# A windowed-attention block on eight cores: turned probabilities stored dense, values weighted in 64-row tiles, the value bias folded into the projection bias

## The chip, the cores and the metric

The kernel runs on the 8 cores of one Trainium2 chip (two dies of four cores). Each core takes 2 of the 16 images and works alone; nothing is exchanged between cores. The metric is the device time in microseconds (us) of the slowest core. PE is TensorE (its matmuls; PEld are its weight loads), DVE is VectorE, ACT is ScalarE, POOL is GpSimd, SP is SyncE, which only issues transfers here.

## The reference

One shifted-window transformer block (window 7, shift 3, 6 heads of 32 channels, 192 channels, hidden size 768) on 16 images of 56 by 56:

```
xn   = layernorm(x) * g1 + b1, rolled by -3, cut into windows of N = 49 tokens
q, k, v = xn @ qkv_w.T + qkv_b            # v's part of qkv_b is the value bias
attn = softmax(q * 32**-0.5 @ k.T + relative_bias + mask)
out  = (attn @ v) @ proj_w.T + proj_b, rolled back
x    = x + out
x    = x + gelu(layernorm2(x) @ fc1_w.T + fc1_b) @ fc2_w.T + fc2_b
```

The rows of a softmax sum to 1, so attn @ (v + bias) = attn @ v + bias.

## The kernel before, in words

A core works through 8 bands (`s` = 0 to 7, called pairs in the code): one row of 8 windows in each of its two images, T = 392 tokens an image. Each fp32 operand of a product is split into a high and a low fp16 half, and a product is three matmuls (hi times hi, hi times lo, lo times hi). `par` is the image, `g` one of 4 couples of neighbouring windows (`b` = 0, 1), `NP` = 64 the rows that a window of 49 tokens takes in a tile that holds a couple, so that a couple lies on rows 0 to 112 (`PROBS`).

The steps around the change, for each band:

- `normalise` (POOL) writes the probabilities. `turn_probs` (PE, 8 steps: 2 images by 4 couples) turns one couple, three matmuls with an identity, into one bank of PSUM.
- `probs_hi` (ACT) and `probs_lo` (DVE) evict that bank as high and low halves. The tile they write, `turned`, has 98 columns a head: window 0's 49 rows fill columns 0 to 48 and window 1's columns 49 to 97, the rest was cleared to zero once, at the start. So each writes two blocks of 64 rows, with one instruction each.
- `attend` (PE, 8 steps) multiplies by the values. A step is 18 matmuls: 6 heads by 3 products, on 113 rows, 32 columns of weights, 98 columns moving. Heads 0 to 3 stand side by side on four groups of 32 columns of the array, heads 4 and 5 on two.
- `attended_hi` (ACT), `attended_lo` (DVE) evict the result with the value bias added, `project` (PE, 20 matmuls) multiplies by the projection. `shortcut` (POOL) adds the projection bias to the residual tile `xs` before, and `projected` (DVE) adds the product to it.

`values`, `scores`, `hidden` (fc1), `contract` (fc2), the activations (`activate`) and the layer norms of other bands are interleaved with them. The order of all steps on each engine is fixed when the kernel is built: `plan()` is a list scheduler over the table `STEPS` (engine, number of steps, length in ns, rank), `NEEDS` (what must be done) and the 8 banks of PSUM. Each engine then runs its steps in that order and waits on semaphores. On PE each matmul comes with its own weight load, so a matmul is two instructions.

## Time and profile before

| | |
|---|---|
| device time, median of 2 runs | 452.02 us (450.74 to 453.31) |
| the profiled execution: its time; span of its slowest core (core 3) | 451.58 us; 449.8 us |
| spans of the 8 cores | 444.5 to 449.8 us |
| busy, of the span: PE, DVE, ACT, POOL | 85%, 78%, 67%, 62% |
| mean granted TensorE clock, core 3 | 0.920 |
| instructions: PE matmuls and weight loads, DVE, ACT, POOL | 4720 and 4720, 926, 639, 349 |

The span runs from the first to the last instruction of a core; the profile's pages show the slowest core. Busy time of PE is the time in which at least one matmul runs; matmuls on different groups of rows or columns of the array overlap, and each carries about 0.2 us until its result has landed, so a short burst looks longer than the time it keeps the next one waiting.

### The profile page before, as it was taken

What the parts mean: (1) busy time and instruction counts of PE and PEld (TensorE: products, weight loads), DVE (VectorE), ACT (ScalarE), POOL (GpSimd) and SP (SyncE); (2) the same over time, 40 slices, a digit from 0 to 9 for tenths busy, and PEclk for the clock granted to TensorE, in tenths of its full rate; (3) what the DMA queues carried; (4) which work ended last, traced back from release to release, by engine and by line L of the source; (5) the groups of instructions that cost most, each with busy time, mean ns of one, the idle gap of its engine ahead of it and who ended that gap; (6) DMA issues with size and microseconds to landing.
All of it is one profiled execution on the core that took longest, in us unless ns stands there. A gap on an engine that the chain in (4) does not pass through costs nothing.

```text
span 449.8 us, 12721 instructions; the slowest of 8 cores (444.5 to 449.8 us)
## 1 busy us (share of the span) xinstructions
PE 384.4 (85%) x4720; PEld 239.9 (53%) x4720; DVE 352.2 (78%) x926; ACT 301.1 (67%) x639; POOL 280.4 (62%) x349
## 2 busy tenths in 40 slices
PE   5996289396989799897989889898989898899996
PEld 2756256363556456563566446563665556565543
DVE  4499999989589968999489968997599948981701
ACT  0345383587847985596946985697847897489491
POOL 5986920847877685665857575676437298337671
PEclk9696599578899999897999999998989999999999
DMA  7941000100010300120010200020000300001011
GB/s 197 316 141 56 1 2 2 55 1 0 4 54 2 107 5 3 55 79 30 3 56 2 107 3 4 1 95 15 3 4 0 109 1 4 1 13 44 1 54 55
DMA packets 5515, 18.97 MB, mean 42 GB/s; under 512 B 704, under 2 KB 2112, under 8 KB 5456
## 3 DMA queue, kind: packets, MB, share of 16 engines
q1 hardware_dynamic: 4496, 14.15, 9.5%
q10 hardware_dynamic: 960, 4.02, 3.0%
q8 instruction: 39, 0.64, 0.6%
q14 instruction: 20, 0.16, 0.1%
HBM read 13.35 MB, written 4.82 MB: 40 GB/s over the span
## 4 chain that ended last, share of the span: by engine, by line
DVE 37%; PE 32%; ACT 11%; issue 10%; POOL 7%; DMA 2%; ACTq 0%; SPq 0%; DVEq 0%; POOLq 0%
PE ps L563 11%; DVE turned L1067 7%; PE ps L787 6%; DVE q_heads L1152 5%; PE ps L559 5%; ACT gelu L931 4%; ACT h_hi L931 4%; POOL h_lo L1308 3%; DVE row_sum L1193 3%; DVE logits L1174 3%; DVE stats L1034 2%; DVE row_max L1185 2%; PE ps L613 2%; DMA stage_b<-in_w_b 2%; PE ps L571 2%
## 5 line engine op out<-in xcount | busy, mean ns | idle before, releaser
L1308 POOL TENSOR_TENSOR h_lo<-gelu,h_hi 128x392 f16<-128x392 f32 x96 | 89.1, 935 | 58.0 <-ACT h_hi L931 56.5
L1067 DVE TENSOR_TENSOR turned<-ps,turned 64x294 f16<-64x294 f32 x128 | 59.0, 461 | 30.5 <-ACT turned L853 28.5
L931 ACT ACTIVATE gelu<-ps,bias 128x392 f32<-128x392 f32 x96 | 60.4, 630 | 21.0 <-PE ps L563 20.9
L1259 POOL TENSOR_TENSOR rstd<-var,power_sb 98x4 f32<-98x4 f32 (+1 forms) x24 | 30.1, 1253 | 59.2 <-DVE less L1045 59.0
L931 ACT ACTIVATE h_hi<-ps,bias 128x392 f16<-128x392 f32 x96 | 60.9, 634 | 0.0
L853 ACT CAST turned<-ps 64x294 f16<-64x294 f32 x128 | 51.7, 404 | 11.3 <-PE ps L709 9.6
L1315 POOL TENSOR_TENSOR logits<-logits,row_max 128x392 f32<-128x392 f32 x48 | 40.3, 858 | 23.2 <-DVE row_max L1185 23.0
L787 PE MATMUL ps<-h_hi,w_hi 128*128 128x392 f16 (+1 forms) x192 | 49.0, 338 | 1.1 <-POOL h_lo L1308 0.8
L1324 POOL TENSOR_TENSOR probs<-expd,row_inv 128x392 f32<-128x392 f32 x48 | 39.6, 844 | 15.3 <-DVE row_inv L1198 12.3
L787 PE MATMUL ps<-h_lo,w_hi 128*128 128x392 f16 (+1 forms) x192 | 48.6, 335 | 0.0
L787 PE MATMUL ps<-h_hi,w_lo 128*128 128x392 f16 (+1 forms) x192 | 48.3, 333 | 0.0
L563 PE MATMUL ps<-x2a_hi,wa_hi 128*128 128x392 f16 x96 | 33.8, 352 | 14.6 <-DVE turned L1067 14.1
L1300 POOL TENSOR_TENSOR xs<-xs,vec 128x784 f32<-128x784 f32 (+1 forms) x32 | 37.6, 1186 | 1.1 <-DMA xs<-in_x_win 1.1
L709 PE MATMUL ps<-ident_sb,probs 113*128 113x113 f32 x192 | 26.2, 282 | 13.4 <-POOL probs L1324 12.6
L842 ACT ACTIVATE x_tok<-ps,shift,rstd 98x192 f32<-98x192 f32 x60 | 25.9, 514 | 15.4 <-POOL shift L1262 15.3
L1152 DVE TENSOR_SCALAR q_heads<-q_full,vec 128x784 f16<-128x784 f16 x48 | 35.5, 796 | 0.2
L563 PE MATMUL ps<-x,wb_hi 128*128 128x392 f16 x96 | 33.6, 350 | 0.0
L563 PE MATMUL ps<-x2a_lo,wa_hi 128*128 128x392 f16 x96 | 33.6, 350 | 0.0
L563 PE MATMUL ps<-x2a_hi,wa_lo 128*128 128x392 f16 x96 | 33.6, 350 | 0.0
L939 ACT ACTIVATE expd<-logits 128x392 f32<-128x392 f32 x48 | 23.6, 526 | 14.7 <-POOL logits L1315 14.4
L1281 POOL TENSOR_SCALAR xtok<-xtok,rstd,shift 98x192 f32<-98x192 f32 x60 | 31.2, 536 | 0.4
L673 PE MATMUL ps<-k_hi,q_heads 64*128 64x49 f16 x768 | 22.2, 188 | 10.0 <-DVE logits L1174 4.8
(147 smaller groups left out, 1031.3 us busy)
## 6 DMA issues: line engine op xcount, KB each, us to landing
xs<-in_x_win SPq DMA_DIRECT2D x8, 588.0 KB, 4.0
out_dram<-xs SPq DMA_DIRECT2D x7, 588.0 KB, 2.9
xtok<-in_x_tok ACTq DMA_DIRECT2D x6, 588.0 KB
xtok<-in_x_tok SPq DMA_DIRECT2D x2, 588.0 KB
score_bias<-in_mask SPq DMA_DIRECT2D x3, 392.0 KB, 10.4
out_dram<-xs SPq DMA_DIRECT2D x3, 196.0 KB, 1.9
stage<-in_w_fc SPq DMA_DIRECT2D x1, 576.0 KB, 15.2
stage_a<-in_w_a SPq DMA_DIRECT2D x1, 480.0 KB, 11.8
```

The source lines that it names most:

```text
L563: nc.tensor.matmul(d, w[rows, cols], a[rows], start=start, stop=stop))
L787: last = nc.tensor.matmul(dst[side(par) if part == 2 else slice(0, CA), 0:T], w2[:, cols], hh[par][:, j, :], start=j == 0 and n == 0, stop ...
L853: last = act.copy(pt_hi_sb[par][rows, g, :, b], by_head(bank("pt", i, u)[rows]))
L931: act.activation(tile, bank("f", i, m)[:, 0:T], ACT.Gelu, bias=bias[:, BF1 + j:BF1 + j + 1], scale=1.0 / W_SCALE).then_inc(done, 1)
L1067: last = dve.tensor_tensor(pt_lo_sb[par][rows, g, :, b], by_head(bank("pt", i, u)[rows]), pt_hi_sb[par][rows, g, :, b], ALU.subtract)
L1152: last = dve.tensor_scalar(q_heads[tile][:, :, :, half, 0:N].rearrange("p a w n -> p (a w) n"), q_full[tile][:, :, :].rearrange("p a (w n) ...
L1259: pool.tensor_tensor(rstd[0:TG, cols], var[0:TG, cols], power_sb[0:TG, cols], ALU.pow).then_inc(chain, 1)
L1281: pool.tensor_scalar(part, part, rstd1[0:TG, i:i + 1], shift1[0:TG, i:i + 1], ALU.mult, ALU.add).then_inc(norm1, 1)
L1300: return pool.tensor_tensor(x1, x1, vec[:, col:col + 1].unsqueeze(2).to_broadcast(list(x1.shape)), ALU.add)
L1308: pool.tensor_tensor(h_lo[par][:, j, :], gelu[:, i % HT, :], h_hi[par][:, j, :], ALU.subtract).then_inc(low_done, 1)
L1315: pool.tensor_tensor(rows, rows, row_max[:, n, :].unsqueeze(2) .to_broadcast([128, NW, N]), ALU.subtract).then_inc(s_shifted, 1)
L1324: pool.tensor_tensor(probs[:, par, p].rearrange("p g b n -> p (g b) n")[:, :, 0:N], expd[:, n % PH, :].rearrange("p (w n) -> p w n", n=N), ...
```

## The change

1. `turned` becomes two dense tiles an image, `pt_hi` and `pt_lo`, 49 columns a head; `probs_hi` and `probs_lo` evict a bank with one instruction of 113 rows by 294 columns.
2. `attend` multiplies each window by itself: rows 0 to 48 or 64 to 112, 32 columns of weights, 49 columns moving, each window of a couple into a bank of its own. Heads 4 and 5 are computed twice, so that all four groups of columns are filled. A step is 48 matmuls.
3. `attended_hi` and `attended_lo` evict the two banks with two copies of 128 by 392, without a bias. `project` takes the copy of heads 4 and 5 on rows 64 to 127 against a weight tile `wp_both`, which holds high halves above low ones; it remains 20 matmuls.
4. The value bias times the projection is worked out once (4 fp32 matmuls of one column, two small transfers for their weights) and added to the projection bias, `proj_bias`. The first `shortcut` waits for it.
5. The lengths of five steps in `STEPS` are changed, and so the planner gives another order on every engine. The ranks are as they were.

```diff
     "row_maxima": ("dve", 6, 480, -15855), "subtract_max": ("pool", 6, 800, -51124),
     "exponent": ("act", 6, 420, 35651), "row_sums": ("dve", 6, 480, -12611),
     "inverse_sums": ("dve", 6, 120, -28118), "normalise": ("pool", 6, 800, 68749),
-    "turn_probs": ("pe", 8, 290, -115417), "probs_hi": ("act", 8, 590, 56746),
-    "probs_lo": ("dve", 8, 750, 61206),
-    "attend": ("pe", 8, 500, 38556), "attended_hi": ("act", 2, 940, 31927),
-    "attended_lo": ("dve", 2, 1080, -2500),
+    "turn_probs": ("pe", 8, 290, -115417), "probs_hi": ("act", 8, 410, 56746),
+    "probs_lo": ("dve", 8, 470, 61206),
+    "attend": ("pe", 8, 300, 38556), "attended_hi": ("act", 2, 980, 31927),
+    "attended_lo": ("dve", 2, 1120, -2500),
     "project": ("pe", 2, 1700, -13943), "shortcut": ("pool", 2, 1200, 64315),
     "projected": ("dve", 3, 480, -46958),
...
-    "shortcut": lambda s, i: [("contracted", 2, s - X_TILES)],
+    "shortcut": lambda s, i: [("contracted", 2, s - X_TILES)] + [("biased", 2, 0)] * (s == 0),
     "projected": lambda s, i: [("project", i // 2, s), ("shortcut", i // 2, s)],
...
 
-        turned = [sb(f"turned{i}", [128, NPAIR * HEADS * 2 * N], f16) for i in range(4)]
-        pt_hi_sb, pt_lo_sb = ([t[:, :].rearrange("p (g h b n) -> p g h b n", h=HEADS, b=2, n=N)
-                               for t in part] for part in (turned[:2], turned[2:]))
-
-        oa_hi, oa_lo = ([sb(f"{n}{i}", [128, T], f16) for i in range(2)] for n in ("oa_hi", "oa_lo"))
-        o3 = [sb(f"o3_{i}", [128, T], f16) for i in range(2)]
+        pt_hi_sb, pt_lo_sb = ([sb(f"{n}{i}", [128, NPAIR, HEADS, N], f16) for i in range(2)]
+                              for n in ("pt_hi", "pt_lo"))
+        zeros = sb("zeros", [128, T], f16)
+
+
+        ob_hi, ob_lo = ([sb(f"{n}{i}", [128, 2, NPAIR, 2, N], f16) for i in range(2)]
+                        for n in ("ob_hi", "ob_lo"))
         stats2, mv2 = sb("stats2", [128, 2 * NPAIR, 6]), sb("mv2", [128, 2 * NPAIR, 2])
...
+                sp.dma_start(stage[:, NWT:NWT + CB], src[:, OPJ + CA:NWT]).then_inc(late_in, 16)
...
+            def value_bias_projected(dst):
+
+                pe.wait_ge(bias_ready, 1)
+                for n in range(2):
+                    cols = slice(OPJ + CA * n, OPJ + CA * n + 128)
+                    nc.tensor.matmul(dst[:, n:n + 1], stage_a[:, cols], bias[:, BVA:BVA + 1],
+                                     start=True, stop=False)
+                    nc.tensor.matmul(dst[:, n:n + 1], stage_b[0:CB, cols], bias[0:CB, BVB:BVB + 1],
+                                     start=False, stop=True)
+
             def warm_up(count):
 
...
-                        pe.wait_ge(late_in, 32)
+                        pe.wait_ge(late_in, 64)
+                        value_bias_projected(bank("s", first, t)[:, T + HT:])
                         biases(bank("s", first, t)[:, T:], OF1, HT, BETA2)
...
-                rows, cols = slice(0, NP + N), slice(TG * g, TG * g + TG)
-                for heads in (range(4), range(4, HEADS)):
+                for part, heads in enumerate(((0, 1, 2, 3), (4, 5, 4, 5))):
+                    cols = slice((NPAIR * part + g) * N, (NPAIR * part + g) * N + N)
                     for n, (v, pt) in enumerate(((hi, pt_hi_), (hi, pt_lo_), (lo, pt_hi_))):
-                        for h in heads:
-                            at = HD * h if h < 4 else CB * par + HD * (h - 4)
-                            last = nc.tensor.matmul(
-                                bank("o", 2 * par + h // 4, u)[at:at + HD, cols],
-                                v[rows, g, HD * h:HD * h + HD], pt[rows, g, h],
-                                start=n == 0, stop=n == 2, skip_group_check=True)
+                        for b in range(2):
+                            rows = slice(NP * b, NP * b + N)
+                            for at, h in enumerate(heads):
+                                last = nc.tensor.matmul(
+                                    bank("o", 2 * par + b, u)[HD * at:HD * at + HD, cols],
+                                    v[rows, g, HD * h:HD * h + HD], pt[rows, g, h],
+                                    start=n == 0, stop=n == 2, skip_group_check=True)
...
-                parts = ([a[par][:, :] for par in range(2)] for a in (oa_hi, oa_lo, o3))
+                (a_hi, b_hi), (a_lo, b_lo) = ([[a[par][:, part].rearrange("p g b n -> p (g b n)")
+                                                for par in range(2)] for part in range(2)]
+                                              for a in (ob_hi, ob_lo))
...
-                    for last in weights_still([bank("pj", par, u)[:, 0:T] for par in range(2)], *parts,
-                                              slice(OPJ, OPJ + CA)):
-                        last.then_inc(pj_full, 1)
+                    cols, dst = slice(OPJ, OPJ + CA), [bank("pj", par, u)[:, 0:T] for par in range(2)]
+                    for par in range(2):
+                        nc.tensor.matmul(dst[par], wa_hi[:, cols], a_hi[par], start=True, stop=False)
+                        nc.tensor.matmul(dst[par], wa_lo[:, cols], a_hi[par], start=False, stop=False)
+                        nc.tensor.matmul(dst[par], wa_hi[:, cols], a_lo[par], start=False, stop=False)
+                        nc.tensor.matmul(dst[par], wp_both[:, 0:CA], b_hi[par], start=False, stop=False)
+                    for par in range(2):
+                        nc.tensor.matmul(dst[par], wb_hi[side(par), cols], b_lo[par][side(par)],
+                                         start=False, stop=True).then_inc(pj_full, 1)
                 else:
                     wait_bank("pj", 2, u)
-                    weights_still_64(bank("pj", 2, u)[:, 0:T], *parts, OPJ + CA).then_inc(pj_full, 1)
+                    cols, dst = slice(OPJ + CA, OPJ + C), bank("pj", 2, u)[:, 0:T]
+                    for n, (w, a) in enumerate(((wa_hi[:, cols], a_hi), (wa_hi[:, cols], a_lo),
+                                                (wa_lo[:, cols], a_hi), (wp_both[:, CA:C], b_hi),
+                                                (wp_both[:, CA:C], b_lo))):
+                        for par in range(2):
+                            last = nc.tensor.matmul(dst[side(par)], w, a[par], start=n == 0, stop=n == 4)
+                    last.then_inc(pj_full, 1)
 
             def to_channels_2(u, i):
...
-                for b in range(2):
-                    rows = slice(NP * b, NP * b + NP)
-                    last = act.copy(pt_hi_sb[par][rows, g, :, b], by_head(bank("pt", i, u)[rows]))
-                last.then_inc(pt_hi, 1)
+                act.copy(pt_hi_sb[par][0:PROBS, g], by_head(bank("pt", i, u)[0:PROBS])
+                         ).then_inc(pt_hi, 1)
 
             def attended_hi(u, par):
 
                 act.wait_ge(o_full, 2 * u + par + 1)
                 wait(act, pj_full, 3 * u)
-                act.activation(oa_hi[par][:, :], bank("o", 2 * par, u)[:, 0:T], ID,
-                               bias=bias[:, BVA:BVA + 1]).then_inc(o_hi, 1)
-                rows = side(par)
-                act.activation(o3[par][rows, :], bank("o", 2 * par + 1, u)[rows, 0:T], ID,
-                               bias=bias[rows, BVB:BVB + 1]).then_inc(o_hi, 1)
+                for b in range(2):
+                    act.copy(ob_hi[par][:, :, :, b, :], by_part(bank("o", 2 * par + b, u))
+                             ).then_inc(o_hi, 1)
 
             def normed_hi_1(t, i):
...
                     weights_lo(hi, lo, stage, slice(OF1, OPJ), gain[:, 2 + part:3 + part])
-                    last = weights_lo(hi, lo, stage, slice(OPJ, NWT), W_SCALE)
-                last.then_inc(fc1_ready, 1)
+                weights_lo(wa_hi, wa_lo, stage_a, slice(OPJ, OPJ + C), W_SCALE)
+                dve.wait_ge(fc1_hi, 5)
+                dve.scalar_tensor_tensor(wp_both[CB:128, :], stage_b[CB:128, OPJ:OPJ + C], W_SCALE,
+                                         wb_hi[CB:128, OPJ:OPJ + C], ALU.mult, ALU.subtract
+                                         ).then_inc(fc1_ready, 1)
 
             def fc2_weights_lo():
...
+                dve.tensor_tensor(pt_lo_sb[par][0:PROBS, g], by_head(bank("pt", i, u)[0:PROBS]),
+                                  pt_hi_sb[par][0:PROBS, g], ALU.subtract).then_inc(pt_lo, 1)
+
+            def attended_lo(u, par):
+
                 for b in range(2):
-                    rows = slice(NP * b, NP * b + NP)
-                    last = dve.tensor_tensor(pt_lo_sb[par][rows, g, :, b],
-                                             by_head(bank("pt", i, u)[rows]),
-                                             pt_hi_sb[par][rows, g, :, b], ALU.subtract)
-                last.then_inc(pt_lo, 1)
-
-            def attended_lo(u, par):
-
-                dve.wait_ge(o_hi, 4 * u + 2 * par + 2)
-                rows, other = side(par), side(1 - par)
-                dve.scalar_tensor_tensor(oa_lo[par][:, :], bank("o", 2 * par, u)[:, 0:T],
-                                         bias[:, BVA:BVA + 1], oa_hi[par][:, :], ALU.add,
-                                         ALU.subtract).then_inc(o_lo, 1)
-                dve.scalar_tensor_tensor(o3[par][other, :], bank("o", 2 * par + 1, u)[rows, 0:T],
-                                         bias[rows, BVB:BVB + 1], o3[par][rows, :], ALU.add,
-                                         ALU.subtract).then_inc(o_lo, 1)
+                    dve.wait_ge(o_hi, 4 * u + 2 * par + b + 1)
+                    dve.tensor_tensor(ob_lo[par][:, :, :, b, :], by_part(bank("o", 2 * par + b, u)),
+                                      ob_hi[par][:, :, :, b, :], ALU.subtract).then_inc(o_lo, 1)
 
             def normalise_1(t, g):
...
+                    dve.scalar_tensor_tensor(proj_bias[:, :], bank("s", n, t)[:, T + HT:T + HT + 2],
+                                             1.0 / QKV_SCALE, vec[:, B_PROJ:B_PROJ + 2], ALU.mult,
+                                             ALU.add).then_inc(proj_bias_ready, 1)
...
-                for others in turned:
-
-                    pool.memset(others[:, :].bitcast(f32), 0.0).then_inc(zeros_ready, 1)
+                pool.memset(zeros[:, :].bitcast(f32), 0.0).then_inc(zeros_ready, 1)
...
-                add_bias(u, i, B_PROJ).then_inc(x_added, 1)
+                if u == 0 and i == 0:
+                    pool.wait_ge(proj_bias_ready, 1)
+                add_bias(u, i, proj_bias).then_inc(x_added, 1)
 
```

How the order moves. The early bands' work moves most; bands 5 and later keep nearly the order that they had. Three places.

PE, band 2, where the values are weighted (`attend`), the last row of the step ahead of it and the first of the step behind it. Before:

```order
L563 MATMUL ps<-xn_1,wb_lo 128x392
L731 MATMUL ps<-turned,v_hi 32x98 x8
L731 MATMUL ps<-turned,v_lo 32x98 x4
L731 MATMUL ps<-turned,v_hi 32x98 x4
L731 MATMUL ps<-turned,v_lo 32x98 x2
...
L559 MATMUL ps<-wa_hi,xna_hi 128x192
```

Those four rows of L731 are one step and stand eight times in a row: 144 matmuls. In the changed kernel:

```order
L580 MATMUL ps<-xn_1,wb_lo 64x392
L751 MATMUL ps<-pt_hi,v_hi 32x49 x8
L751 MATMUL ps<-pt_lo,v_hi 32x49 x8
L751 MATMUL ps<-pt_hi,v_lo 32x49 x8
...
L568 MATMUL ps<-wa_hi,xna_hi 128x192
```

The three rows of L751 are half a step and stand sixteen times in a row: 384 matmuls, 768 instructions, and nothing between them but the waits for the halves of each couple. Bands 4 and 5 have the same; bands 0, 1, 3 and 7 have them in pieces of one, three or four steps, band 6 seven steps and one.

PE, band 3, where the last two score steps of the band (L691) now stand behind `contract` of band 1, and a single `attend` step behind them, ahead of `hidden` of band 2 (L572):

```order
L691 MATMUL ps<-k_lo,q_heads 128x49 x2
L691 MATMUL ps<-k_hi,q_heads 128x49 x2
L751 MATMUL ps<-pt_hi,v_hi 32x49 x8
L751 MATMUL ps<-pt_lo,v_hi 32x49 x8
L751 MATMUL ps<-pt_hi,v_lo 32x49 x8
...
L572 MATMUL ps<-x2a_hi,wa_hi 128x392
```

In the kernel before all eight steps of this band stood together.

POOL, the first band: `subtract_max` (logits), `shortcut` (xs), `normalise` (probs), `normalise_1` of later bands (xtok). Before, from the first `shortcut` on:

```order
L1300 TENSOR_TENSOR xs<-xs,vec 128x784
L1259 TENSOR_TENSOR rstd<-var,power_sb 98x8
L1262 TENSOR_TENSOR shift<-less,rstd 98x8
L1300 TENSOR_TENSOR xs<-xs,vec 128x392
L1281 TENSOR_SCALAR xtok<-xtok,rstd,shift 98x192 x8
```

In the changed kernel:

```order
L1353 TENSOR_TENSOR probs<-expd,row_inv 128x8x49
L1344 TENSOR_TENSOR logits<-logits,row_max 128x392
L1329 TENSOR_TENSOR xs<-xs,proj_bias 128x784
L1329 TENSOR_TENSOR xs<-xs,proj_bias 128x392
L1353 TENSOR_TENSOR probs<-expd,row_inv 128x8x49 x3
```

The first band's `shortcut` stood ahead of the first softmax and now stands inside it, between the last subtraction and the last three normalisations.

## Rows read from the trace of the kernel before

**Rows 1.** The page, section 1: busy us, share of the span, instructions.
```profile
PE 384.4 (85%) x4720; PEld 239.9 (53%) x4720; DVE 352.2 (78%) x926; ACT 301.1 (67%) x639; POOL 280.4 (62%) x349
```

**Rows 2.** Busy time by stretch, core 3 (columns in the first row; stretch, length first).
```profile
core 3: us, PE busy (x) PEld busy (x) DVE busy (x) ACT busy (x) POOL busy (x), PEclk, DMA share, GB/s
165.00:217.00 52.00, 46.83 (x577) 28.01 (x575) 43.40 (x112) 36.63 (x80) 32.88 (x42) 0.90 0.11 37
```

**Rows 3.** The chain of waits: its shares by line, then pieces (start us, us, what).
```profile
by line: PE ps L563 11.1%; issue 9.8%; DVE turned L1067 6.6%; PE ps L787 6.1%; DVE q_heads L1152 5.2%; PE ps L559 5.1%; ACT gelu L931 3.8%; ACT h_hi L931 3.6%; POOL h_lo L1308 2.9%; DVE row_sum L1193 2.7%; DVE logits L1174 2.7%; DVE stats L
...
169.17 0.45 PE ps L731 x18
169.61 3.82 PE ps L559 x40
...
207.39 0.48 DVE turned L1067
```

**Rows 4.** Waits: engine, line, waited for, total us, times, longest.
```profile
PE ps L563 <- DVE turned L1067: 14.1, 6, 3.2
```

**Rows 5.** Groups by line and shape: busy us, mean ns | idle before.
```profile
L1067 DVE TENSOR_TENSOR turned<-ps,turned 64x294 f16<-64x294 f32 x128 | 59.0, 461 | 30.5 <-ACT turned L853 28.5
L853 ACT CAST turned<-ps 64x294 f16<-64x294 f32 x128 | 51.7, 404 | 11.3 <-PE ps L709 9.6
...
L1126 DVE TENSOR_TENSOR x2a_lo<-ps,x2a_hi 128x392 f16<-128x392 f32 x16 | 8.6, 562 | 0.2
L1123 DVE TENSOR_TENSOR x<-ps,x 64x392 f16<-64x392 f32 x16 | 9.0, 564 | 2.5 <-ACT x L916 2.1
L1076 DVE SCALAR_TENSOR_TENSOR oa_lo<-ps,bias,oa_hi 128x392 f16<-128x392 f32 x16 | 9.9, 622 | 1.7 <-ACT o L863 1.0
L860 ACT ACTIVATE oa_hi<-ps,bias 128x392 f16<-128x392 f32 x16 | 9.4, 585 | 1.5 <-PE ps L731 1.3
L919 ACT CAST x2a_hi<-ps 128x392 f16<-128x392 f32 x16 | 7.3, 486 | 0.2
L1300 POOL TENSOR_TENSOR xs<-xs,vec 128x784 f32<-128x784 f32 x16 | 24.2, 1514 | 1.1 <-DMA xs<-in_x_win 1.1
L1300 POOL TENSOR_TENSOR xs<-xs,vec 128x392 f32<-128x392 f32 x16 | 13.7, 859 | 0.0
```

**Rows 6.** By stretch, L731 alone: length, PE busy (matmuls), PEld busy, clock, DMA.
```profile
219.30:221.45 2.15, 2.07 (x126) 1.92 (x126) 1.00 0.03 8
```

**Rows 7.** The same of the score matmuls, L673 alone (64 rows, 49 columns moving).
```profile
177.60:178.50 0.90, 0.82 (x48) 0.76 (x48) 1.00 0.00 0
```

**Rows 8.** Timeline of PE, core 3, inside the attend steps of band 6.
```profile
372.44 0.21 PE L731 MATMUL ps<-turned,v_hi 113*32 113x98 f16 x1
374.02 0.25 PE L731 MATMUL ps<-turned,v_hi 113*32 113x98 f16 x5 [1.38 <-issue]
```

**Rows 9.** The same moment on cores 0 and 6.
```profile
370.82 0.25 PE L731 MATMUL ps<-turned,v_hi 113*32 113x98 f16 x5 [1.12 <-issue]
368.81 0.25 PE L731 MATMUL ps<-turned,v_hi 113*32 113x98 f16 x5 [1.31 <-issue]
```

**Rows 10.** The page, section 3: packets, MB, share of 16 engines.
```profile
q8 instruction: 39, 0.64, 0.6%
q14 instruction: 20, 0.16, 0.1%
```

**Rows 11.** By stretch, core 3, the work ahead of the gap (columns as rows 2).
```profile
370.30:372.45 2.15, 2.15 (x141) 1.99 (x135) 1.27 (x3) 2.12 (x5) 2.15 (x3) 1.00 0.04 8
```

**Rows 12.** By stretch, core 3, around a fall of the clock (columns as rows 2).
```profile
203.70:207.10 3.40, 1.63 (x15) 0.57 (x12) 3.40 (x7) 3.34 (x8) 2.47 (x3) 1.00 0.00 0
207.10:214.00 6.90, 5.99 (x20) 2.25 (x20) 6.67 (x24) 2.96 (x7) 3.23 (x4) 0.51 0.01 2
214.00:217.40 3.40, 3.40 (x22) 1.56 (x20) 0.45 (x2) 3.09 (x7) 2.20 (x3) 1.00 0.02 5
```

27 lines of the change are left out of this document (16 added, 11 removed).

## The prediction

> **What bounds the kernel now.** I read the page's busy times first, then the busy time by stretch, the chain of waits, and the waits and groups behind its pieces. PE is busy 85% of the span, DVE 78% [rows 1]. In one band's time, 52 us in the middle of the kernel, PE works 46.83 us and DVE 43.40 [rows 2]: no engine is full, the end is set by a chain that changes engines. It runs through PE and DVE in turn. Evicting the low halves of the turned probabilities holds 6.6% of it [rows 3], 29.7 us of 449.8, and PE waits for that step 14.1 us ahead of `hidden` and its like [rows 4]. The weighting of the values (`attend`, L731) is followed at once on the chain by `values` (L559) [rows 3], so time added to it is added to the path, unless PE had stood idle for as long anyway: it does so for 52.0 - 46.8 = 5.2 us a band [rows 2].
>
> **Evictions.** 128 subtractions of 64 by 294 on DVE at 461 ns become 64 of 113 by 294. Rows cost nothing: 128 by 392 takes 562 ns and 64 by 392 takes 564 [rows 5]. So DVE gets back 64 x 0.461 = 29.5 us and ACT 64 x 0.404 = 25.9 us [rows 5]. Half the chain's share of the first goes: **-14.8 us**. I cost ACT's half at nothing by itself: its cover is DVE and PE, which come later at each couple; what it gives is in the slack below. `attended`: 32 subtractions go from 622 to about 562 ns and 32 evictions on ACT from 585 to about 486 [rows 5], 1.9 and 3.2 us; the strided target is not in these rows, but the same step of the layer norm writes dense and the difference can hardly exceed what is gained. **-2 us** (0 to -5).
>
> **The matmuls of `attend`, if only the array counted.** Today 126 of them keep PE busy 2.07 us [rows 6], less 0.2 until the last has landed, so 14.8 ns each: 2.1 us a band for 144. For tiles of 64 rows with 49 columns moving the nearest row is the scores: 48 in 0.82 us [rows 7], 13.4 ns each less the same tail, 27 ns for a pair on the two halves of the array. A new step is six rounds of eight matmuls on eight tiles: 6 x 27 ns = 0.16 us against 0.27. A band would take 1.3 us, and the whole kernel gain up to 6.8 us of PE.
>
> **What feeds PE.** Here I choose otherwise. In band 6 PE stands still in the middle of an `attend` step, at a matmul that waits for nothing: 1.38 us with "issue" as the cause [rows 8]. The other cores do it at the same instruction, for 1.12 us on core 0, 1.31 on core 6 [rows 9]. Queue q8 carries instructions: 39 packets, 0.64 MB, 16.4 KB each [rows 10]. PE has 9,440 matmuls and weight loads, the other engines 1,914 together [rows 1], and q14's 0.16 MB are a quarter of q8's: so q8 is PE's, and a packet is some 250 of its instructions. Ahead of the gap 141 matmuls and 135 loads, a packet's worth, pass in 2.15 us [rows 11]; it is the densest place of the trace (scores and `attend` back to back). From the start of that stretch, 370.3 us, to the end of the gap, 374.02, are 3.7 us; where the gap is 1.12 us, 3.4. I read it as the time that the next packet needs once the one before it is begun: PE can't take more than a packet's worth of instructions in about **3.4 us**.
>
> Now the change. `attend` goes from 18 to 48 matmuls a step, 288 to 768 instructions a band, each half as long or shorter. In the order of bands 2, 4 and 5 all 768 follow each other: 3.1 packets, of which two lie wholly inside. They take 2 x 3.4 us; the rest, some 137 matmuls in 17 rounds of 27 ns, 0.45 us: 7.3 us against 2.1. Counted along the changed order, two instructions a matmul, 14 packets over the eight bands lie wholly or nearly so within `attend` steps (two a band from band 1 on). 14 x 3.4 + 8 x 0.45 - 8 x 2.1 = 47.6 + 3.6 - 16.8: **+34 us** of PE. The ends: -6.8 us, if no packet is ever late, and 14 x 3.7 + 3.6 - 16.8 = +39. I take 34, since it is the reading of the one gap on eight cores. If only four tiles ran side by side, a band would take 2.6 us, still less than the packets want, so the number does not hang on that.
>
> The Trainium skill, page "Runtime: NRT & Kernel Launch", section "Instruction fetch mechanics", says that instructions come in blocks of 16 KiB, 256 of them, that the next block is fetched while the current one runs, and that crossing a boundary is "mostly hidden". The size agrees with the packets' 16.4 KB; that it is hidden does not agree with the 1.12 to 1.38 us gap. By that rule the sum would lack the +34 us and what hangs on it.
>
> **The clock.** After a stretch in which PE was busy 1.63 of 3.40 us the granted clock fell to 0.51 for 6.9 us, and 20 matmuls of `hidden` took 5.99 us, where at 1.00 22 take 3.40 [rows 12]. While it waits for packets, PE would be busy some 0.6 us in 3.4, less than there. So most of the starved stretches will be followed by half clock, at 1.7 us lost per 3.4 us of it: 7 bands x 1.7 = 12 us (up to 24), less one or two falls of today that go with the wait for L1067: **+10 us**.
>
> **The start.** `shortcut` of band 0, 1.51 + 0.86 us with its second half (1514 ns is the row [rows 5]; the second has half the elements, so between 0.75 and 1.5), moves on POOL into the first softmax and waits for the new bias: **+2 us** (0 to 5, with the next two bands' in front of their softmax). Four fp32 matmuls and two small transfers are behind a load that comes long before its use; the smaller clearing of `zeros` is off the path: nothing. If that cover fails, a microsecond or two.
>
> **Slack.** While PE waits for packets, DVE, ACT and POOL catch up, all with less to do. Of PE's 5.2 us idle a band, 41 in eight, the 14.1 for L1067 are counted already; of the other 27 I let a third or so go: **-10 us** (0 to -27).
>
> Sum, against the profiled execution of 451.6 us (span 449.8; 0.4 us under the median of 452.0): 451.6 - 14.8 - 2 + 34 + 10 + 2 - 10 = 470.8. **I predict 471 us.**
>
> **Rivals.**
>
> 1. *Starved, but inside the slack* (443 to 461, 0.17). The packets arrive late as above, but PE's stalls only take the place of its waits, and the clock stays up: 451.6 + 34 - 14.8 - 2 + 2 - 27 = 444 at best. For it: 5.2 us idle a band. Against: `values` follows `attend` directly on the chain.
> 2. *The faster side: instructions are in time* (428 to 443, 0.17). The mechanism: fetching runs ahead whenever PE waits, and the gap in band 6 was something else. Place: `attend`; price: 0 instead of +34 and +10. Then 451.6 - 14.8 - 2 - 3.4 (half of 6.8) + 2 = 433. It decides if a packet can follow in less than the 0.42 us (125 matmuls, 15.6 rounds of 27 ns) in which PE would use one up. For it: q8 is busy 0.6% of the time. Against: eight cores stop at one instruction. The rule of the Trainium skill's page "Runtime: NRT & Kernel Launch", named above, would give this time.
> 3. *The clock stays low* (492 to 515, 0.06). Half clock after every starved stretch and twice as long: +24 instead of +10, packets at 3.7 us: 451.6 + 39 + 24 - 14.8 - 2 + 2 = 500.
> 4. The new order alone costs or gives a few us in bands 0 to 3; the ranks were not changed with the lengths. I see no wait in it that is larger than the terms above, so it only widens them.
>
> **How the numbers follow.** The forecast (462 to 492) has 0.60. A change of 2%, 9 us, is about what a measurement can tell from none. Slower by over 2% (above 461): 0.60 + 0.06 = 0.66; within 2%: 0.17; faster: 0.17. The range from 443 to 492 leaves out rival 2 and rival 3, some 0.2.
>
> **What would show it.** In the profile after: L1067's successor 64 times at about 461 ns and ACT's at 404 (evictions right); gaps of 2 to 3 us within `attend` with "issue" as the cause, two a band, about 250 instructions apart, and some 15 more packets on q8 (starvation right); the 384 matmuls of a band taking some 7 us. If they take under 2.5 us, rival 2 holds. The granted clock after each burst shows the clock term; the prediction falls if PE's idle time elsewhere shrinks as much as the gaps add.

## The result, and the profile after

The changed kernel takes **493.4 us** (median of 11 runs, 491.7 to 496.8) against 452.6 for the kernel before (10 runs): ratio 1.089, 95% interval 1.085 to 1.094. I had predicted 471 with a range to 492, so the direction was right and the size wrong by 22 us, just outside the range. Executions in which the cores of one die showed a lower clock and a longer time are left out of every median and comparison of the experiments below, which left one time each for e12 and e13 and is why these two kernels were run again as e15 and e14.

The page of the profiled execution, core 0: the span; busy us, share, instructions [rows 1 answers]; the granted clock in 40 slices, in tenths; the queue that carries instructions [rows 10]; the chain of waits by engine.

```profile
span 492.1 us, 16453 instructions; the slowest of 8 cores (486.6 to 492.1 us)
...
PE 414.7 (84%) x6648; PEld 264.7 (54%) x6648; DVE 312.4 (63%) x863; ACT 269.3 (55%) x576; POOL 275.1 (56%) x346
...
q8 instruction: 54, 0.88, 0.7%
...
PE 61%; DVE 13%; issue 11%; POOL 7%; ACT 4%; DMA 2%; SPq 0%; ACTq 0%; DVEq 0%; POOLq 0%
```

DVE and ACT have 40 and 32 us less to do and the kernel is 42 us longer. The chain, which ran through PE and DVE in turn, now is PE for 61%. The instruction queue carries 15 packets more than the 39 of [rows 10].

The waits of PE: engine, line, what it waited for, us in total, times, longest.

```profile
PE ps L751 <- issue: 22.8, 14, 2.7
PE ps L728 <- POOL probs L1353: 17.4, 3, 8.0
...
PE ps L631 <- issue: 3.0, 1, 3.0
...
PE ps L691 <- issue: 2.3, 2, 1.7
...
PE ps L568 <- issue: 1.2, 1, 1.2
```

"issue" in front of `attend` (L751) is what [rows 8] showed once, for 1.38 us: PE stands still, no semaphore is missing. It is there 14 times now, 22.8 us; 11 of the 14 are longer than 1 us. Three further lines have 6.5 us of it. Of these 6.0 stand right behind `attend`, at the end of a packet that began in it; 0.5 stand ahead of the first scores, where PE of the kernel before waits 3.9 us in the same way, which the prediction had not read. In all, PE's issue waits went from 5.7 to 29.3 us. The 14.1 us for which `hidden` waited for DVE [rows 4] have no successor here.

The chain of waits inside one band, in pieces: start us, length us, what.

```profile
337.34 0.08 issue
337.42 1.75 PE ps L751 x182
339.18 2.55 issue
341.72 0.25 PE ps L751 x6
341.97 0.10 issue
342.07 1.23 PE ps L751 x94
343.30 2.67 issue
345.97 0.81 PE ps L751 x72
346.78 0.08 issue
346.86 1.28 PE ps L568 x7
```

The weighting of this band takes 9.4 us, from 337.42 to 346.86. PE works 4.0 of them. The `attend` matmuls alone, by piece (columns: stretch, length, PE busy, PEld busy, clock, DMA):

```profile
337.42:339.18 1.76, 1.75 (x184) 1.65 (x185) 1.00 0.00 0
341.72:343.30 1.58, 1.48 (x126) 1.25 (x125) 0.50 0.00 0
```

126 matmuls with their loads stand between the two long stalls, 252 instructions. Of the stalls of over 1 us, five follow another within the same stretch or right behind it, and each time 126 or 127 matmuls lie between. That is the size of a packet. The times from one resumption to the next are 4.25 us here and 3.3 to 4.0 us for the other four.

The packets themselves can be seen. This is what DMA moved on this core from 338 to 348 us, in 40 slices of 0.25 us; the three entries are the three packets of q8, and nothing else was moved:

```profile
GB/s 0 0 0 0 0 66 0 0 0 0 0 0 0 0 0 0 0 0 0 0 0 0 66 0 0 0 0 0 0 0 0 0 0 0 0 0 0 0 0 66
```

Taken in finer slices, they are entered at 339.4, 343.7 and 347.8 us. PE goes on at 341.72 and 345.97, 2.3 us after an entry. In all 14 stalls of this run that are longer than 1 us, 11 in `attend` and 3 behind it, it is 2.2 to 2.6 us, and 2.8 us for the gap of [rows 8]. So every long stall ends a nearly fixed time after a packet of instructions.

Busy time by stretch, core 0, of the same place (columns as [rows 2]).

```profile
337.40:344.00 6.60, 3.23 (x310) 2.92 (x310) 4.42 (x8) 2.17 (x6) 2.44 (x3) 0.72 0.02 5
344.00:347.50 3.50, 1.45 (x79) 1.31 (x80) 0.14 (x1) 0.67 (x2) 0.00 (x0) 0.50 0.00 0
347.50:351.00 3.50, 3.50 (x25) 2.42 (x23) 1.11 (x3) 1.42 (x4) 0.00 (x0) 0.56 0.02 5
351.00:354.40 3.40, 3.40 (x31) 1.93 (x30) 2.62 (x6) 1.00 (x3) 0.00 (x0) 1.00 0.03 7
```

The granted clock falls to the 1.2 GHz level within the starved stretch and stays there after it is over: from 347.5 us PE is busy all of 3.50 us, at 0.56 on the mean. By 351 us it is back at 1.00, the 2.4 GHz level. The cores' mean clock is 0.857 to 0.864, against 0.920 to 0.935 before.

The step that pays for it is `values`, which stands behind `attend`. One of its groups of matmuls, before and after (from 60 us on):

```profile
L559 PE MATMUL ps<-wa_lo,xna_hi 128*128 128x192 f16 x56 | 13.8, 246 | 0.0
...
L568 PE MATMUL ps<-wa_lo,xna_hi 128*128 128x192 f16 x56 | 18.5, 330 | 0.0
```

The same matmuls take 246 ns on the mean before, 252 in e4 below, 331 and 328 in e9 and e8, and 246 again in e10.

The evictions, grouped by line and shape [rows 5 answers].

```profile
L1100 DVE TENSOR_TENSOR pt_lo<-ps,pt_hi 113x294 f16<-113x294 f32 x64 | 26.2, 449 | 2.0 <-ACT pt_hi L887 2.0
L887 ACT CAST pt_hi<-ps 113x294 f16<-113x294 f32 x64 | 23.6, 418 | 30.3 <-PE ps L728 30.0
L1107 DVE TENSOR_TENSOR ob_lo<-ps,ob_hi 128x392 f16<-128x392 f32 x32 | 16.6, 560 | 23.2 <-ACT ob_hi L895 23.2
L895 ACT CAST ob_hi<-ps 128x392 f16<-128x392 f32 x32 | 14.1, 502 | 39.2 <-PE ps L751 39.2
```

They cost about what was expected (449 and 418 ns for 461 and 404; 560 and 502 for 562 and 486). But ACT now waits 39.2 us for `attend` in front of `ob_hi`.

### Where the span went

PE's busy time splits by line. This is PE's busy time over the whole span with the matmuls of `attend` alone, then all of it; before, after, the run "e4_one_eviction" (below), which has the evictions of the new kind and none of the new matmuls, and of "e1_old_lengths" (below), the changed kernel in nearly the old order, `attend` alone.

```profile
0.00:450.00 450.00, 20.77 (x1152) 0.92 0.13 42
...
0.00:450.00 450.00, 384.42 (x4720) 0.92 0.13 42
```

```profile
0.00:492.00 492.00, 32.43 (x3072) 0.86 0.13 39
...
0.00:492.00 492.00, 414.68 (x6648) 0.86 0.13 39
```

```profile
0.00:422.00 422.00, 20.52 (x1152) 0.92 0.14 45
...
0.00:422.00 422.00, 376.32 (x4720) 0.92 0.14 45
```

```profile
0.00:484.00 484.00, 33.26 (x3072) 0.85 0.12 40
```

| us | before | one eviction (e4) | changed, old order (e1) | changed | breaks of two (e10) |
|---|---|---|---|---|---|
| span | 449.8 | 422.5 | 484.1 | 492.1 | 446.6 |
| PE busy in `attend` | 20.8 | 20.5 | 33.3 | 32.4 | 31.7 |
| PE busy elsewhere | 363.7 | 355.8 | 373.5 | 382.3 | 358.7 |
| PE idle | 65.4 | 46.2 | 77.3 | 77.4 | 56.2 |
| its issue waits | 5.7 | 6.3 | 39.7 | 29.3 | 6.1 |
| its other waits | 55.1 | 35.5 | 33.0 | 43.4 | 46.0 |

(The last two rows are sums over the waits of PE; they leave out 4 to 5 us of idle time that the profile gives no cause. Each column is the slowest core of its run.)

From e4 to the changed kernel are 69.6 us: 11.9 for `attend`'s own matmuls, 31.2 idle, 26.5 for the other matmuls, whose number hardly changes and which are longer because the clock is lower. Of the 31.2, issue waits are 23.0; the rest are waits for POOL, DVE and DMA. At nearly one order, from e4 to e1, it is 61.6: 12.8, 31.1 and 17.7. The new order of the changed kernel has 10 us less of issue waits than e1, but as much more of others, and 9 us more of slow matmuls.

### The profile page after: what moved, and what is told of

Its sections match the earlier page's. It is cut to its first block, busy times and chain, and to the rows that moved or that the text cites. A ratio compares the mean times of both kernels' runs of the same rounds, so it can differ in the third digit from the quotient of the medians.

```text
span 492.1 us, 16453 instructions; the slowest of 8 cores (486.6 to 492.1 us)
## 1 busy us (share of the span) xinstructions
PE 414.7 (84%) x6648; PEld 264.7 (54%) x6648; DVE 312.4 (63%) x863; ACT 269.3 (55%) x576; POOL 275.1 (56%) x346
## 4 chain that ended last, share of the span: by engine, by line
PE 61%; DVE 13%; issue 11%; POOL 7%; ACT 4%; DMA 2%; SPq 0%; ACTq 0%; DVEq 0%; POOLq 0%
PE ps L572 16%; PE ps L821 14%; PE ps L568 9%; PE ps L751 5%; PE ps L728 4%; POOL h_lo L1337 4%; PE ps L580 2%; PE ps L631 2%; DMA stage_b<-in_w_b 2%; PE ps L691 2%; DVE logits L1201 2%; DVE stats L1069 2%; DVE q_heads L1179 1%; PE ps L620 1%; ACT h_hi L963 1%
## 5 line engine op out<-in xcount | busy, mean ns | idle before, releaser
L1287 POOL TENSOR_TENSOR rstd<-var,power_sb 98x4 f32<-98x4 f32 (+1 forms) x24 | 30.3, 1263 | 77.3 <-DVE less L1080 77.1
L821 PE MATMUL ps<-h_hi,w_hi 128*128 128x392 f16 (+1 forms) x192 | 51.5, 353 | 1.7 <-ACT x_tok L878 1.0
L821 PE MATMUL ps<-h_hi,w_lo 128*128 128x392 f16 (+1 forms) x192 | 50.8, 349 | 0.0
L887 ACT CAST pt_hi<-ps 113x294 f16<-113x294 f32 x64 | 23.6, 418 | 30.3 <-PE ps L728 30.0
L1201 DVE SCALAR_TENSOR_TENSOR logits<-ps,score_bias 128x392 f32<-128x392 f32 x48 | 25.3, 549 | 22.8 <-PE ps L691 22.7
L751 PE MATMUL ps<-pt_lo,v_hi 49*32 49x49 f16 x1024 | 28.6, 196 | 10.0 <-issue 10.0
L1168 DVE SCALAR_TENSOR_TENSOR q_full<-ps,bias,q_full 128x392 f16<-128x392 f32 x24 | 14.3, 617 | 33.9 <-ACT q_full L928 20.4
L895 ACT CAST ob_hi<-ps 128x392 f16<-128x392 f32 x32 | 14.1, 502 | 39.2 <-PE ps L751 39.2
L751 PE MATMUL ps<-pt_hi,v_lo 49*32 49x49 f16 x1024 | 29.3, 198 | 7.4 <-issue 7.4
L728 PEld LDWEIGHTS ps<-ident_sb,probs 113*128 113x128 f32 x192 | 22.7, 159 | 23.7 <-POOL probs L1353 19.0
L1223 DVE TENSOR_REDUCE row_sum<-expd 128x8 f32<-128x392 f32 x48 | 25.4, 546 | 13.1 <-ACT expd L971 12.8
L572 PE MATMUL ps<-x2a_hi,wa_hi 128*128 128x392 f16 x96 | 32.1, 334 | 0.6 <-DVE x2a_lo L1153 0.5
L572 PE MATMUL ps<-x,wb_hi 128*128 128x392 f16 x96 | 31.6, 329 | 0.0
L572 PE MATMUL ps<-x2a_hi,wa_lo 128*128 128x392 f16 x96 | 31.6, 329 | 0.0
```

The costliest lines, as they stand in the source:

```text
L572: nc.tensor.matmul(d, w[rows, cols], a[rows], start=start, stop=stop))
L728: last = nc.tensor.transpose(bank("pt", i, u)[:, 128 * p:128 * p + PROBS], probs[0:PROBS, par, p, g], ident_sb[0:PROBS, 0:PROBS])
L751: last = nc.tensor.matmul(bank("o", 2 * par + b, u)[HD * at:HD * at + HD, cols], v[rows, g, HD * h:HD * h + HD], pt[rows, g, h], start=n = ...
L821: last = nc.tensor.matmul(dst[side(par) if part == 2 else slice(0, CA), 0:T], w2[:, cols], hh[par][:, j, :], start=j == 0 and n == 0, stop ...
L1201: dve.scalar_tensor_tensor(logits[:, n % PH, :], bank("s", n, t)[:, 0:T], HD ** -0.5 / (QKV_SCALE * QKV_SCALE), score_bias[:, int(t >= PLA ...
L1223: dve.tensor_reduce(row_sum[:, n, :], windows(expd[:, n % PH, :]), AX.X, ALU.add).then_inc(p_sum, 1)
```

## The experiments

Theory A: PE's instructions come too slowly for `attend`, so that what costs is their number in an unbroken stretch, first by the stalls and then by the clock that falls with them. Rivals were the order of the steps (B), the own rate of the small matmuls (C, E), neighbouring matmuls on one column group (D), and others named in the texts. All ratios are to the kernel before, run beside each.

### The order alone

`e1_old_lengths` is the changed kernel with the planner's old step lengths; `e2_new_lengths` is the kernel before with the new ones.

```
-    "attend": ("pe", 8, 300, 38556), "attended_hi": ("act", 2, 980, 31927),
+    "attend": ("pe", 8, 500, 38556), "attended_hi": ("act", 2, 940, 31927),
```

(and likewise `probs_hi`, `probs_lo`, `attended_lo`; in e2 the other way round)

> The changed kernel, planned with the step lengths of the kernel before (probs_hi 590, probs_lo 750, attend 500, attended_hi 940, attended_lo 1080), so that TensorE's order is nearly that of before. Theory A (TensorE's instructions come too slowly through attend, and the clock falls behind each such stretch; the order matters little): within 1.5% of the changed kernel, 486 to 500 us. Theory B (the new order of the steps, hidden and values work moved around attend, is what costs): most of the loss goes, 460 to 472 us.

Measured: 487.3 us (485.9 to 490.5), ratio 1.082 (1.076 to 1.087).

> The kernel before, planned with the step lengths of the changed kernel: the order alone, none of its instructions changed. Theory A (instruction supply and clock): within 1.5% of before, 449 to 459 us. Theory B (the order costs): 465 us or more.

Measured: 458.0 us, ratio 1.016 (1.012 to 1.021). The new order costs 7 us in the kernel before, more than I allowed under theory A by the letter (1.6% for 1.5). In the changed kernel it is 6 us by the medians and 3 by the ratios (1.089 and 1.082), whose intervals overlap. Either is far from theory B. What `attend` waits for in e1:

```profile
PE ps L751 <- issue: 36.2, 18, 2.7
```

With the old lengths all eight `attend` steps stand together in seven of the eight bands, where the changed kernel has them so in three, and there is more starvation, not less.

### The number of instructions alone

`e3_split_columns` and `e9_two_pieces` cut each attend matmul of the kernel before in two, `e8_three_pieces` in three. Columns and values stay, evictions and order too. In e3 the two pieces of a head follow one another and their accumulations are interleaved, which changes their sums, so its time alone is used. e9 finishes one piece before the next:

```
-                    for n, (v, pt) in enumerate(((hi, pt_hi_), (hi, pt_lo_), (lo, pt_hi_))):
-                        for h in heads:
+                    for a, b in ((0, N), (N, TG)):
+                        for n, (v, pt) in enumerate(((hi, pt_hi_), (hi, pt_lo_), (lo, pt_hi_))):
+                            for h in heads:
...
-                                v[rows, g, HD * h:HD * h + HD], pt[rows, g, h],
+                                v[rows, g, HD * h:HD * h + HD], moving[:, a:b],
```

> The kernel before, with each attend matmul of 98 columns cut in two of 49 (the same weights loaded twice): 36 weight loads and matmuls a step in place of 18, 288 more instruction pairs a band, the same columns, the same order, nothing else changed. Theory A (packets of 256 instructions arrive too late in a dense stretch, and the granted clock falls behind it): 9 more packets, some 1.5 to 3 us each with the clock's part, 465 to 482 us, with gaps on TensorE of 1 to 3 us that wait for no semaphore and a clock below 0.9 behind attend. Theory C (only the matmuls' own rate, about 8.4 ns a pair, counts): 18 x 64 x 8.4 ns = 9.7 us at most, 452 to 462 us.

Measured: 489.4 us, ratio 1.086 (1.081 to 1.090).

> The kernel before, each attend matmul in two pieces of 49 columns as in the run before it, but all three products of the first window's columns for four heads come ahead of those of the second window's, so that neighbouring matmuls load weights into different column groups as they do in both kernels. 36 weight loads and matmuls a step, 9 more packets. Theory A (instruction supply, then the clock): again 480 to 492 us, since the number of instructions is the same. Theory D (two matmuls in a row on one column group made the split slow, not the number of instructions): 452 to 465 us.

Measured: 490.7 us, ratio 1.087 (1.082 to 1.091).

> The kernel before, each attend matmul in three pieces of 34, 32 and 32 columns, all products of a piece ahead of the next: 54 weight loads and matmuls a step, against 18 in the kernel before, 36 in the run with two pieces (490.8 us) and 48 in the changed kernel. 18 more packets than before. Theory A (number of instructions): linear with the two pieces, 453 + 2 x 38 = 529 us; if the first stalls are the dear ones, less, 505 to 520 us. Theory C (something other than the number of instructions in the two pieces): 500 us or less.

Measured: 517.8 us, ratio 1.145 (1.138 to 1.152). Their waits on PE, e9 first:

```profile
PE ps L733 <- issue: 25.5, 14, 2.3
PE ps L563 <- DVE turned L1069: 13.0, 7, 3.3
```

```profile
PE ps L733 <- issue: 44.2, 20, 2.8
PE ps L563 <- DVE turned L1069: 13.0, 7, 3.2
```

PE's busy time in `attend`, e9:

```profile
0.00:489.00 489.00, 28.56 (x2304) 0.88 0.12 39
```

Nothing but the number of instructions differs from the kernel before, and 18 more matmuls a step bring 25.5 us of stalls, 38 us of time and a clock of 0.874 to 0.901. By span it is 39.1 us: 7.8 for `attend`'s own matmuls, 12.9 for the others at the lower clock (376.5 for 363.7) and 18.4 idle. Theory A stands and D falls (e3 and e9 agree). C, which allowed 9.7 us for the pieces' own rate, has the 7.8 right and falls as the whole account. The range of A for e3 was too low (482 at most), since I had taken the clock's part too low again. The next 18 cost 27 us more. The first stalls are the dearer ones because they bring the clock down once: in e8 the other matmuls take 372.1 us, no more than in e9.

Were the stalls on top of PE's other waits, or in their place? For the most part on top: its issue waits are 25.0 us longer in e9 than before, its other waits 6.8 us shorter. In e8 it is 45.2 and 7.0.

In the changed kernel the count can be lowered too, by leaving the second pass over heads 4 and 5 out: `(0, 1, 2, 3), (4, 5, 4, 5)` becomes `(0, 1, 2, 3), (4, 5)`, 36 matmuls a step.

> The changed kernel without the second pass over heads 4 and 5: 36 weight loads and matmuls an attend step in place of 48 (left out: these two heads' copy in partitions 64 to 127, so the product of their high part with the low part of the projection's weights). Order, evictions and projection as they are. Theory A (the count of instructions sets the stalls and the clock's fall): 192 matmuls a band, 6 packets in all fewer per two bands, stalls from 31 to some 20 us, 465 to 478 us. Theory H (the separation of the windows, and the change's other parts, cost it whatever the count): 484 us or more.

Its one time was 473.5 us.

> The changed kernel without the second pass over heads 4 and 5, 36 matmuls an attend step (left out: their copy in partitions 64 to 127, so the product of their high part with the low part of the projection's weights), again. From its one undisturbed time, 473.5 us: 470 to 478 us, a third or more of the 41 us gone with a quarter of attend's instructions. Theory H (the count does not matter): 484 us or more.

Measured: 474.8 us (473.9 to 475.9), ratio 1.049 (1.046 to 1.052). A quarter of the instructions is 18.6 us, 15.6 us of issue waits in `attend` in place of 22.8, and 48 packets on q8 in place of 54.

### The evictions alone

`e4_one_eviction`, the kernel before:

```
-                for b in range(2):
-                    rows = slice(NP * b, NP * b + NP)
-                    last = act.copy(pt_hi_sb[par][rows, g, :, b], by_head(bank("pt", i, u)[rows]))
-                last.then_inc(pt_hi, 1)
+                act.copy(pt_hi_sb[par][0:PROBS, g, :, 0], by_head(bank("pt", i, u)[0:PROBS])
+                         ).then_inc(pt_hi, 1)
```

and the same for `probs_lo` on DVE.

> The kernel before, with probs_hi and probs_lo each one instruction of 113x294 in place of two of 64 and 49 rows, written to the first window's columns alone (left out: the second window's columns, so the separation of the two windows; attend's matmuls keep their number and shapes). It is the term for the evictions by itself. As predicted: the relief of VectorE's and ScalarE's evictions is worth 14.8 us, 437 us. Rival: other work takes up what is freed, 445 to 452 us.

Measured: **424.9 us**, ratio 0.942 (0.939 to 0.946). The relief is 26 us, not 14.8, and nothing takes it up. By the table above 19 of it are idle time of PE, and 8 are matmuls outside `attend` that have become shorter: `hidden`, no longer behind a wait for the low halves, takes 329 ns a matmul in place of 350. In the chain of that run by line PE has become the bound, 61% in place of 32%, and the low halves have left the head of the list where [rows 3] had them.

```profile
by line: PE ps L563 21.8%; PE ps L787 13.1%; PE ps L559 5.7%; PE ps L709 4.8%; PE ps L571 4.7%; issue 4.2%; PE ps L613 3.3%; PE ps L731 3.1%; POOL h_lo L1302 2.9%; DVE stats L1032 2.3%; DMA stage_b<-in_w_b 2.2%; POOL rstd L1253 1.8%; DVE lo
```

`e6_two_evictions` undoes this part in the changed kernel:

```
-                act.copy(pt_hi_sb[par][0:PROBS, g], by_head(bank("pt", i, u)[0:PROBS])
-                         ).then_inc(pt_hi, 1)
+                for rows in (slice(0, NP), slice(NP, PROBS)):
+                    last = act.copy(pt_hi_sb[par][rows, g], by_head(bank("pt", i, u)[rows]))
+                last.then_inc(pt_hi, 1)
```

> The changed kernel with probs_hi and probs_lo each in two instructions again, of 64 and 49 rows (same values). One eviction instruction a tile was worth 26 us in the kernel before with its dense matmuls unchanged. Theory F (in the changed kernel TensorE bounds, so the relief is hidden there): 491 to 499 us, less than 1.5% above the changed kernel. Theory G (the relief is real there too, and the rest of the change costs 66 us rather than 40): 510 to 520 us.

Measured: 510.8 us, ratio 1.134 (1.125 to 1.143), 17 us over the changed kernel (20 by the ratios). So the relief is real there too, if smaller, and theory F falls; G's range holds it. What the rest of the change costs, the new matmuls above all, is hence about 68 us by e4 (493.4 less 424.9) or 58 by e6 (510.8 less 453): more than the net result shows.

### Breaking the stretch up

`e5_interleaved` is the changed kernel with a few more entries in the table that holds steps of the planner back. It changes no instruction.

```
+AFTER.update({("hidden", 2): ("attend", 1, 1), ("attend", 2): ("hidden", 1, -1),
+              ("hidden", 4): ("attend", 3, 1), ("attend", 4): ("hidden", 3, -1),
+              ("queries_keys", 1): ("attend", 5, -1), ("attend", 6): ("queries_keys", 1, 1)})
```

> The changed kernel with its attend steps broken up by wide steps on TensorE through six more entries of AFTER: in the middle of the band hidden 2 to 5 of the band before stand between attend 3 and 4, and queries_keys 1 of the next band between attend 5 and 6. Same instructions. Theory A (256 instructions take longer to arrive than a dense stretch takes to use them): fewer stalls that wait for no semaphore (8 to 10 in place of 14) and less time at half clock, 470 to 485 us. Theory E (the 48 small matmuls a step cost their time wherever they stand): 488 to 498 us.

Measured: **451.4 us** (ratio to the kernel before 0.998, 0.994 to 1.002; the expectations below call this run by 452.7, the median of all its executions): 41 us less than the changed kernel with the same instructions in another order. Theory A is borne out in kind; its 470 to 485 us undervalued the cover. Theory E is out. What is left in front of `attend`:

```profile
PE ps L754 <- issue: 7.9, 6, 2.4
```

`e10_pairs` breaks up all of it, two `attend` steps at a time, with two `hidden` or one `queries_keys` step between:

```
+AFTER.update({("hidden", 1): ("scores", 1, 1), ("hidden", 2): ("attend", 1, 1),
+              ("attend", 2): ("hidden", 2, -1), ("hidden", 4): ("attend", 3, 1),
+              ("attend", 4): ("hidden", 4, -1), ("queries_keys", 1): ("attend", 5, -1),
+              ("attend", 6): ("queries_keys", 1, 1)})
```

> The changed kernel with attend broken up more finely by entries of AFTER: in the middle of the band two attend steps, hidden 2 and 3, two attend steps, hidden 4 and 5, two attend steps, queries_keys 1 of the next band, two attend steps. The first four steps are no longer together as they were in the run at 452.7 us. Theory A (a packet of 256 instructions must arrive beside the work of one before): the last stalls go too, 440 to 449 us, below both kernels. Rival (what bounds at 452.7 us is the rest: TensorE's wide work and the softmax): 450 to 456 us.

Measured: **448.1 us** (446.9 to 449.2), ratio 0.990 (0.987 to 0.993). It is faster than both kernels, by 1% against the one before, and inside theory A's 440 to 449. (It has e4's relief of the evictions too, so that the separate windows still cost more than e4's 424.9.) Its waits on PE:

```profile
PE ps L755 <- DVE pt_lo L1104: 4.8, 1, 4.8
PE ps L755 <- issue: 4.7, 5, 1.5
```

18 us of the 22.8 in front of `attend` are gone. Its busy time of PE, `attend` alone and all (the last column of the table "Where the span went"):

```profile
0.00:446.00 446.00, 31.69 (x3072) 0.92 0.14 43
...
0.00:446.00 446.00, 390.36 (x6648) 0.92 0.14 43
```

Its timeline, PE, around one pair of steps (start us, busy us, instructions, and in brackets the idle time ahead):

```profile
305.25 0.34 PE L576 MATMUL ps<-x,wb_lo 64*128 64x392 f16 x2
305.52 0.22 PE L755 MATMUL ps<-pt_hi,v_hi 49*32 49x49 f16 x8
...
305.96 0.22 PE L755 MATMUL ps<-pt_hi,v_hi 49*32 49x49 f16 x8
...
306.25 0.25 PE L755 MATMUL ps<-pt_hi,v_lo 49*32 49x49 f16 x8
306.50 0.33 PE L576 MATMUL ps<-x2a_hi,wa_hi 128*128 128x392 f16 x1
```

Two steps, 96 matmuls, take 0.98 us there, from 305.52 to 306.50, and no stall follows. The first step takes 0.44 us: this is what 48 small matmuls cost at full clock when their instructions are there. Before, the 144 of a band took 2.07 us for 126 of them [rows 6], 0.27 us for 18.

`e13_single_breaks` has one `hidden` step in each break in place of two.

> The changed kernel with pairs of attend steps parted by one hidden step each (3, 4, 5 of the band before, some 1.7 to 2.0 us each) in place of two as in the run at 448.1 us. Theory A (a packet takes 3.3 to 4 us from its start to its use, a pair of attend steps 0.8 us, so one step of 2 us is not quite enough cover): 449 to 458 us, a few us over the run with two. Rival (any break will do): 445 to 449 us.

Its one time was 444.8 us.

> The changed kernel with pairs of attend steps parted by one hidden step each, again. From the one undisturbed time of it, 444.8 us: 443 to 448 us, at or under the run with two hidden steps between pairs (448.1 us), and 1 to 2% under the kernel before. If that one time was lucky: 449 us or more, as first expected.

Measured: ratio 0.988 (0.984 to 0.993), at about 447 us, the same as with two steps within the intervals. So theory A's reckoning of how long a break must be failed: one `hidden` step, 1.7 us, is enough ("any break will do"). I had set a break against the 3.3 to 4 us between resumptions. The 2.2 to 2.8 us from a packet to its use, seen above, may be the better measure: a pair of steps and a break are 2.7 us. No run tests that.

Are the entries simply a better order, whatever the matmuls? `e11_before_interleaved` puts those of e5 into the kernel before.

> The kernel before with the same entries of AFTER as the changed kernel at 452.7 us had: attend's 18 matmuls of 98 columns a step, 288 instructions a band, broken up by hidden and queries_keys. Theory A (the entries help because they hide late packets; the kernel before hardly has any): within 1.5% of before, 446 to 460 us. Rival (the entries are a better order for any version): 440 us or less, and the changed kernel at 452.7 us still pays for its instructions.

Measured: 462.2 us, ratio 1.022 (1.016 to 1.027): a little over theory A's range, and the rival falls. The same entries gain 41 us where 768 instructions a band stood together, and lose 10 where 288 did: as an order they cost something, and they pay only by the late packets that they hide.

### Work put into the starved stretch

`e7_filler`, the changed kernel with a matmul that nobody needs behind each `attend` step:

```
+                wide = zeros[:, :].bitcast(f32)
+                last = nc.tensor.matmul(bank("o", 2 * par, u)[:, 2 * NPAIR * N:512], wide[:, 0:128],
+                                        wide[:, 0:120], start=True, stop=True,
+                                        skip_group_check=True)
```

> The changed kernel with one more matmul behind each attend step, of float32 zeros, 128 rows, 120 columns, into columns 392 to 511 of the same bank, which nobody reads: 64 more, each about 0.2 us at full clock and 0.4 us at half, so 13 to 20 us of TensorE work. Theory A (attend waits for its instructions and the clock falls for want of work): the filler lies beside the wait for instructions, no slower than the changed kernel, 484 to 495 us, with less time at half clock. Theory E (TensorE works through attend at its own rate): 13 us or more on top, 504 to 515 us.

Measured: 500.8 us, ratio 1.109 (1.105 to 1.114), between the two. PE's line for the filler and its wait in `attend`:

```profile
L756 PE MATMUL ps<-zeros 128*128 128x120 f32 x128 | 36.8, 377 | 0.0
...
PE ps L751 <- issue: 13.8, 15, 1.6
```

36.8 us of matmuls, two instructions for each of the 64 and twice as long as I had reckoned, cost 7 us of time (9 by the ratios). 9 us of the issue waits are gone and the clock is 0.866 to 0.886. The filler lies largely beside the wait, which speaks for A; it isn't free, so it is no remedy. Useful wide work is.

## Why the prediction missed, term by term

- **Packets late, +34: right in sum.** In `attend` PE is busy 32.4 - 20.8 = 11.7 us longer, and waits for issue 22.8 us where it waited 1.4: together 33. The count held (15 packets more; 14 stalls in `attend`, about two a band), and the cause held (e9 has it alone). That the sum came out so close is partly luck, since sizes inside it were off and made up for each other. From one resumption to the next are 3.3 to 4.25 us, not 3.4. The matmuls at a stretch's start run from packets already there, 184 of them in 1.75 us, so that fewer are waited for. And a step takes 0.44 us and not 0.16: I had drawn 27 ns for a round of eight tiles from the scores [rows 7]; 48 matmuls in 0.44 us are 9 ns each, 73 a round. That was hidden in the packets' time here and shows as soon as they are in time (31.7 us in e10, the table's last column).
- The issue waits outside `attend` were not in my count: 6.5 us, against 4.3 before and 5.0 in e4. So they add about 2.
- **The clock, +10: the largest miss, and a step that failed.** Other matmuls take 382.3 us where e4 has 355.8: +26.5, of which I had 10. The mechanism was as told, on the row that I had [rows 12]: the clock falls with a starved stretch and stays low beyond it, when PE has full work. I charged it once for each of seven bands, at 1.7 us. Measured, it is 3.3 us a band. Of the 26.5 some 9 come with the new order (17.7 in e1), which I had put at nothing.
- **Evictions, -14.8 and -2: mis-sized the other way.** e4 measures -26 for the first (27.3 by span; I expected 437 us and it was 425), e6 17 to 20 in the changed kernel. Taking half of the chain's share assumed that another engine's work would come due directly behind. But PE's wait of 14.1 us [rows 4] went whole, its wait for the low halves in front of `attend` fell from 4.1 to 1.7 us, and 8 us were `hidden` matmuls behind these waits that ran at a higher clock, for which I had no term (I had a fall or two of it in the clock's). What of this is ACT's half, which I had costed at nothing, no run separates. The durations themselves were right, those of `attended` too; what the latter are worth was not measured apart.
- **Slack, -10: wrong, the other step that failed.** PE had 65.4 us of idle time, and I let a third of what wasn't yet counted absorb stalls. In the changed kernel it absorbed nothing: against e4 the issue waits grew by 23.0 us and the other waits did not shrink, they grew by 7.9. In nearly one order (e4 to e1) they shrank by 2.5 us while issue waits grew by 33.4; in e9 by 6.8 against 25.0. Most of PE's idle time stands elsewhere in the band and is no cover for a stall that stands ahead of `values` on the path.
- **The start, +2**: not seen. `attend` begins at 59.6 us on the core shown where it began at 63.5, and no wait for the new bias shows. It wasn't measured apart.
- **Order (rival 4, "a few us")**: 3 to 7 us by e1 and e2. I put nothing for it in the sum; it is contained in the measured terms above and below.

Added up with measured sizes, by span: -27.3 for the evictions, +11.9 for `attend`'s matmuls, +31.2 idle, +26.5 clock: 42.3 us, by which the two spans differ. My sum had +34 where 43.1 were found (the difference is 8 us of waits for other engines and DMA that came with the new order, and some 1.5 of issue waits outside `attend`), 10 for the clock's 26.5, +2 for a start that was not seen, and -26.8 of reliefs where -27.3 were found. That the reliefs agree is luck: 12 us of mine, the slack and `attended`, had another reason. 9.1 + 16.5 - 2 - 0.5 = 23.1 us, by which the span was missed.

Rival 1 (stalls inside the slack) and rival 2 (instructions in time) fell. Rival 3 had named the size, 492 to 515, and given it 0.06. Its two differences from my sum, more than twice the clock's price and no slack used, are what the runs showed; its 14.8 for the evictions was as much too small as mine. The Trainium skill, page "Runtime: NRT & Kernel Launch", section "Instruction fetch mechanics", says that crossing a block is "mostly hidden". For the wide matmuls and for e10_pairs, where the wide steps run between, the trace agrees: 54 packets and 4.7 us of issue waits in `attend`. For the dense stretch it doesn't: 22.8 us in 14 waits.
